# Second chunk of the input staged in its own buffers, cosine angles on ScalarE, and waits reordered at the joint and the tail

### What does this kernel compute?

```python
x = x + ln(attn(ln(x)))          # gated attention, then a feed-forward block
x = x + ln(ffn(ln(x)))

def attn(x):                     # x: (2048, 1024) for each core
    x = ln(x, ln1_w, ln1_b)
    qk, v, gate = silu(x @ Wqk.T + bqk), silu(x @ Wv.T + bv), silu(x @ Wg.T + bg)
    qq, lq, qkk, lk = (rope(qk * gamma[i] + beta[i]) for i in range(4))   # sin and cos of position
    quad = relu(qq @ qkk.T / 64 + bias) ** 2 @ v         # in groups of 64 tokens
    lin = lq @ (lk.T @ v / 2048)
    return ln((gate * (quad + lin)) @ Wo.T + bo, ln2_w, ln2_b)

def ffn(x):                      # W_fc, W_proj rounded to 8 bits, one scale for each matrix
    h = gelu(x @ q8(W_fc).T + b_fc + 2 * (x @ A_fc.T) @ B_fc.T)
    return h @ q8(W_proj).T + b_proj + 2 * (h @ A_proj.T) @ B_proj.T
```

### Which lines change?

The second chunk of x (tiles 4 to 7) gets four buffers of its own, in the upper half of Y, which is not yet used; its four loads no longer wait for the first chunk to be normalised. The loads of tiles 8 to 15 keep their waits. The first two gate weight loads on GpSimd's queue lose their waits for staged tiles and stand behind the third reciprocal root. The cosine's angles are made by ScalarE as absolute values of the turns, where VectorE made them by a comparison and a subtraction, and one of the two cosine tables is made before the first evictions and the other behind them. At the joint, TensorE's wait for all 64 gated tiles ahead of Wo tile 5 goes; ScalarE evicts the first LoRA product ahead of the last layer-norm step's wait; VectorE quantises a fifth W_fc tile in place of a fourth W_proj tile inside the layer-norm steps. At the tail, VectorE makes the second half of the last output tile straight from PSUM, while ScalarE and then VectorE make the first, and the halves are stored in the other order.

```diff
-NP0 = 4
+NP0 = 3
+    STG2 = at("STG2", 4 * 1024, F32, RY + 16 * KB)
+    def x_at(n):
+        if 4 <= n < 8:
+            return STG2[:, (n - 4) * 1024:(n - 3) * 1024]
+        return stg_at(n)
...
             for n in range(NT):
-                if n >= 4:
+                if n >= 8:
                     sp.wait_ge(zdone_s, n - 3)
...
-            for nh in range(2):
+            for nh in (1, 0):
                 cols = slice(nh * 512, (nh + 1) * 512)
-                sp.wait_ge(out_s, NT + nh)
+                sp.wait_ge(out_s, NT + 1 - nh)
...
             rstd(1, 2, 4)
-            g.wait_ge(stg_s[1], 32)
+            rstd(2, 4, 6)
             g.dma_start(out=WB[:, :], in_=wg_h[0]).then_inc(wg_s[0], 16)
-            rstd(2, 4, 6)
+            g.dma_start(out=WC[:, :], in_=wg_h[1]).then_inc(wg_s[1], 16)
             rstd(3, 6, 8)
-            g.wait_ge(stg_s[3], 32)
-            g.dma_start(out=WC[:, :], in_=wg_h[1]).then_inc(wg_s[1], 16)
...
-            pe.wait_ge(gt_s, 64)
             for t in range(5, NT):
                 wo_tile(t)
...
-            for c in range(0, ND, 2):
-                y_out(0, c)
+            a.activation(out=RND, in_=TURN, func=AF.Abs).then_inc(cosa_s, 1)
             a.wait_ge(ms_s, 1)
             a.wait_ge(cosa_s, 1)
-            for sl in (8, 10):
+            def cos_table(sl):
                 a.activation(out=TABv[:, :, sl, :], in_=RND, func=AF.Sin,
                              bias=HPI[:, :], scale=-2 * PI_LO
                              ).then_inc(tab_s, 1)
+            cos_table(8)
+            for c in range(0, ND, 2):
+                y_out(0, c)
+            cos_table(10)
...
+                if i == NT - 1:
+                    a.wait_ge(qs_s, 1)
+                    lora1_out(0)
                 if i < LN_ACT:
                     a.wait_ge(lnv_s, i + 1)
...
-                if i == NT - 1:
-                    a.wait_ge(qs_s, 1)
-                    lora1_out(0)
...
-            def cos_angles():
-                v.wait_ge(ang_s, 3)
-                v.wait_ge(turn_s, 1)
-                v.scalar_tensor_tensor(out=RND, in0=TURN, scalar=0.25,
-                                       in1=TURN, op0=OP.is_ge,
-                                       op1=OP.subtract).then_inc(cosa_s, 1)
...
+            def last_half(ps):
+                t = NT - 1
+                o = (t % 2) * 4
+                at_o = (t % 2) * 1024 + 512
...
+                v.wait_ge(lns_s, LN_ACT + t + 1)
+                v.scalar_tensor_tensor(
+                    out=OUT[:, at_o:at_o + 512], in0=ps[:, 512:1024],
+                    scalar=LA[:, o:o + 1], in1=X2T[:, at_o:at_o + 512],
+                    op0=OP.mult, op1=OP.add).then_inc(dv, k_dv.up())
+                v.wait_ge(dv, k_dv.n)
+                v.wait_ge(lbl_s, 1)
+                v.tensor_scalar(
+                    out=OUT[:, at_o:at_o + 512], in0=OUT[:, at_o:at_o + 512],
+                    scalar1=LB[:, o:o + 1], scalar2=0.0, op0=OP.add,
+                    op1=OP.add).then_inc(out_s, 1)
...
-                if i in (9, 11, 13, 15):
+                if i in (9, 11, 13):
                     quant_pj((i - 9) // 2)
+                elif i == 15:
+                    quant_fc(4)
             n_pj = NP0
             for o1 in range(4, NF):
-                quant_fc(o1)
+                if o1 > 4:
+                    quant_fc(o1)
...
             for t in range(8, NT):
                 final(t, PP[(t - 8 + 2) % 3])
+                if t == NT - 1:
+                    last_half(PP[(t - 8 + 2) % 3])
                 final_add(t)
```

More of the change, by code:

```diff
@@ L283, in build_nc @@
     stg_s = [sm("staged%d" % i) for i in range(4)]
+    x1_s = [sm("second_chunk%d" % i) for i in range(4)]
     wqk_s = sm("ld_wqk")
@@ L338, in build_nc @@
     ofin_s = sm("ffn_ln_out")
+    lbl_s = sm("last_bias")
     dv = sm("dve_step")
@@ L362, in _ @@
             for n in range(NT):
-                if n >= 4:
+                if n >= 8:
                     sp.wait_ge(zdone_s, n - 3)
-                sp.dma_start(out=stg_at(n), in_=x_h[n * 128:(n + 1) * 128, :]
-                             ).then_inc(stg_s[n % 4], 16)
+                sp.dma_start(out=x_at(n), in_=x_h[n * 128:(n + 1) * 128, :]
+                             ).then_inc(x1_s[n - 4] if 4 <= n < 8
+                                        else stg_s[n % 4], 16)
             for i in range(64):
@@ L1180, in final_out @@
                 a.wait_ge(lns_s, LN_ACT + t + 1)
[L1181 to L1184, removed]
+                if t < NT - 1:
+                    a.activation(out=LB[:, o:o + 1], in_=NM[:, o:o + 1],
+                                 func=ident, scale=LA[:, o:o + 1]
+                                 ).then_inc(ab_s, k_ab.up())
+                    a.wait_ge(ab_s, k_ab.n)
+                else:
+                    a.activation(out=LB[:, o:o + 1], in_=NM[:, o:o + 1],
+                                 func=ident, scale=LA[:, o:o + 1]
+                                 ).then_inc(lbl_s, 1)
+                    a.wait_ge(lbl_s, 1)
                 if t >= 2:
                     a.wait_ge(ot_s[t % 2], 16 * (t // 2))
[L1187 to L1193, removed]
+                n = 1024 if t < NT - 1 else 512
+                at_o = (t % 2) * 1024
+                a.activation(out=OUT[:, at_o:at_o + n], in_=ps[:, 0:n],
+                             func=ident, bias=LB[:, o:o + 1],
+                             scale=LA[:, o:o + 1]).then_inc(ofin_s, 1)
             for i in range(NT):
@@ L1243, in x_stats @@
                 for tt in range(t0, t1):
-                    x = stage_wait()
+                    if k == 1:
+                        v.wait_ge(x1_s[tt], 16)
+                        x = x_at(4 + tt)
+                    else:
+                        x = stage_wait()
                     stats(x[:, 0:512], x[:, 512:1024], tt, mv3[:, tt, :])
@@ L1263, in x_norm @@
                     v.tensor_scalar(out=zx_at(4 * k + tt),
-                                    in0=stg_at(4 * k + tt), scalar1=m,
+                                    in0=x_at(4 * k + tt), scalar1=m,
                                     scalar2=RV[:, o + tt:o + tt + 1],
@@ L1482, in ln_step @@
                     v.wait_ge(zev_s, u + 1)
+                    if i == 1:
+                        v.wait_ge(ln2_s, 32)
                     v.tensor_mul(out=z[:, :], in0=z[:, :], in1=LN2W[:, :]
@@ L1523, in final @@
                              ).then_inc(lnv_s, 1)
+            def last_half(ps):
+                t = NT - 1
+                o = (t % 2) * 4
+                at_o = (t % 2) * 1024 + 512
+                v.wait_ge(x2l_s[t % 2], 16 * (t // 2 + 1))
+                v.wait_ge(ot_s[t % 2], 16 * (t // 2))
+                v.wait_ge(lns_s, LN_ACT + t + 1)
[9 more added lines that the diff above has]
+                    op1=OP.add).then_inc(out_s, 1)
             def final_add(t):
                 v.wait_ge(x2l_s[t % 2], 16 * (t // 2 + 1))
[L1527 to L1535, removed]
+                n = 1024 if t < NT - 1 else 512
+                at_o = (t % 2) * 1024
+                v.wait_ge(ofin_s, t + 1)
+                v.tensor_add(out=OUT[:, at_o:at_o + n],
+                             in0=OUT[:, at_o:at_o + n],
+                             in1=X2T[:, at_o:at_o + n]).then_inc(out_s, 1)
             angles()
@@ L1544, in _ @@
                 y_out_vec(0, c)
-            cos_angles()
             v.tensor_single_scalar(out=E16[:, :], in_=PIDX[:, :], scalar=16.0,
@@ L1593, in _ @@
             gated(3, 1, 2)
-            v.wait_ge(ln2_s, 32)
             ln_step(0)
```

### What does the profiler show before the change?

The page is one execution under the profiler, slowest core; times in us unless marked ns, Lnnn a source line. Parts: engine busy times, 40 slices in busy tenths (PEclk is TensorE's granted clock), DMA queues, the critical chain, the costliest instruction groups (busy, mean ns, idle before and its releaser), DMA issues.

```text
span 954.2 us, 13466 instructions; the slowest of 8 cores (950.8 to 954.2 us)
## 1 busy us (share of the span) xinstructions
PE 913.7 (96%) x4790; PEld 419.5 (44%) x4790; DVE 499.7 (52%) x852; ACT 358.4 (38%) x496; POOL 103.6 (11%) x129
## 2 busy tenths in 40 slices
PE   2989999999999999899998999999999999999996
PEld 1445445445445444444433444444444444444442
DVE  7787666706616348888884677314124333112212
ACT  3767644434334314676752323012113332311011
POOL 4210000000000001444440000001000000000000
PEclk9999999999999999999999999999999999999998
DMA  9934667678935592757789889603116443000111
GB/s 203 211 101 137 195 159 196 209 156 183 261 87 172 51 186 68 148 100 133 150 232 221 264 280 275 212 1 133 55 46 166 144 143 111 1 34 34 67 67 45
DMA packets 53634, 134.40 MB, mean 141 GB/s; under 512 B 21568, under 2 KB 22208, under 8 KB 52032
## 3 DMA queue, kind: packets, MB, share of 16 engines
q1 hardware_dynamic: 43104, 97.14, 35.8%
q0 software_dynamic: 10176, 36.26, 18.4%
q10 hardware_dynamic: 288, 0.14, 0.1%
HBM read 136.23 MB, written 12.58 MB: 156 GB/s over the span
## 4 chain that ended last, share of the span: by engine, by line
PE 73%; DVE 15%; DMA 6%; issue 3%; ACT 1%; DVEq 0%; SPq 0%; ACTq 0%; POOLq 0%
PE PP L889 22%; PE PP L849 19%; PE PP L621 10%; PE PP L639 10%; DVE ST L1223 4%; DVE ST L1225 3%; DMA STG<-wfc 3%; PE PP L652 3%; PE PP L671 2%; DMA STG<-x 1%; PE PP L900 1%; DVE STG L1416 1%; DMA WOL<-wo 1%; PE PP L678 1%; DVE ZT L1483 1%
## 5 line engine op out<-in xcount | busy, mean ns | idle before, releaser
L849 PE MATMUL PP<-Y,WB 128*128 128x512 bf16 x1024 | 228.6, 381 | 6.5 <-DVE WB L1420 5.5
L889 PE MATMUL PP<-WPJ,H 128*128 128x512 bf16 x840 | 185.4, 379 | 0.0
L849 PEld LDWEIGHTS PP<-Y,WB 128*128 128x128 bf16 x1024 | 98.0, 98 | 129.0 <-issue 16.9
L1158 ACT ACTIVATE H<-PP,COLS,QS 128x1024 bf16<-128x1024 f32 x64 | 73.6, 1200 | 145.8 <-PE PP L866 145.8
L889 PEld LDWEIGHTS PP<-WPJ,H 128*128 128x128 bf16 x840 | 82.0, 98 | 99.6 <-issue 1.3
L1416 DVE TENSOR_SCALAR STG<-STG,QS 128x1024 f32<-128x1024 f32 x96 | 75.7, 789 | 88.2 <-PE PP L849 57.3
L1223 DVE BATCH_NORM_STATS2 ST<-PP 128x6 f32<-128x512 f32 x31 | 21.5, 693 | 150.0 <-PE PP L911 141.2
L1387 DVE TENSOR_TENSOR U<-PP,U 128x512 bf16<-128x512 f32 x64 | 42.8, 691 | 98.9 <-PE PP L678 82.7
L1370 DVE TENSOR_REDUCE MXP<-STG 128x1 f32<-128x1024 f32 x64 | 75.5, 1211 | 8.4 <-DMA STG<-wfc 4.4
L1025 ACT ACTIVATE U<-PP,COLS 128x512 bf16<-128x512 f32 x64 | 43.8, 685 | 56.2 <-PE PP L639 55.8
L1013 ACT ACTIVATE V<-PP 128x512 bf16<-128x512 f32 x64 | 37.4, 595 | 68.0 <-PE PP L621 68.0
(11 more groups left out here) (164 smaller groups left out, 1050.5 us busy)
## 6 DMA issues: line engine op xcount, KB each, us to landing
STG<-wfc SPq DMA_DIRECT2D x96, 512.0 KB, 5.0
STG<-wpj SPq DMA_DIRECT2D x64, 512.0 KB, 5.8
STG<-x SPq DMA_DIRECT2D x16, 512.0 KB, 8.8
out<-OUT POOLq DMA_DIRECT2D x15, 512.0 KB, 3.3
XB<-x POOLq DMA_DIRECT2D x16, 256.0 KB, 5.8
scr_x<-XB POOLq DMA_DIRECT2D x16, 256.0 KB, 3.3
X2T<-scr_x POOLq DMA_DIRECT2D x16, 256.0 KB, 4.4
WA<-wv POOLq DMA_DIRECT2D x2, 1024.0 KB, 13.3
```

Source lines behind the costliest of these rows:

```text
L849: m = pe.matmul(ps[:, nh * 512:(nh + 1) * 512], WF[:, (o1 % 4) * 1024 + c * 128: (o1 % 4) * 1024 + (c + 1) * 128], y_at(h, c, nh * 512, 51 ...
L889: pe.matmul(ps[:, nh * 512:(nh + 1) * 512], H[:, f * 1024 + i * 128: f * 1024 + (i + 1) * 128], wpj_at(f)[:, nh * 512:(nh + 1) * 512], sta ...
L1158: a.activation(out=H[:, o1 * 1024:(o1 + 1) * 1024], in_=ps[:, :], func=AF.Gelu, bias=BFCC[:, o1:o1 + 1], scale=QS[:, 3:4]).then_inc(hev_s, 1)
```

### What were the times without the change?

| | |
|---|---|
| time, median of 3 runs | 955.55 us (955.09 to 1083.61) |
| the profiled execution's own time | 955.75 us |
| its span, slowest of 8 cores | 954.2 us (cores 950.8 to 954.2) |
| granted TensorE clock | 0.992 to 0.996 |
| TensorE busy with matmuls | 913.7 us, 96% |
| VectorE busy | 499.7 us, 52% |
| ScalarE busy | 358.4 us, 38% |
| GpSimd busy | 103.6 us, 11% |
| chain that ended last | TensorE 73%, VectorE 15%, DMA 6% |

### What did the forecast say?

The prediction took TensorE to bound the kernel, busy 913.7 of 954.2 us. Opening 2.0, joint 4.1 and tail 0.9 us made 7.0 us less, so 948.5 us, range 945.5 to 952.

### Did it help?

Run time stayed within half a per cent, down by 0.36%.

The changed kernel takes 0.9964 of the time before (95% interval 0.9952 to 0.9977). The forecast was 7.0 us less; measured is half of that, about 3.4 us (0.36% of 956.7). The profiled execution took 951.35 us, with a span of 949.8 us on its slowest core; the eight cores lie between 942.2 and 949.8 us, where those of the kernel before lay between 950.8 and 954.2.

A forecast was written before the change was run, and what follows sets the result against it.

The forecast's parts named there:

- the joint: Ahead of and into the feed-forward block: 3.3 + 0.9 + 2.1 less about 2.2 returned, net 4.1 us won.
- the tail: Last output tile: its two evictions, 1.45 us in a row, run beside VectorE's half instead, winning about 0.9 us.
- the opening: Start of the kernel: about 2.8 us of TensorE waits won, less 0.8 us for v weights, net 2.0 us.
- TensorE's wait for all gated tiles: At the joint, ahead of Wo tile 5: the 3.3 us wait goes at once.
- the fifth quantised tile: Of the 5.5 us wait for quantised tiles, 2.1 us is this tile's and goes, as it is ready earlier.
- the wait for the last ZT eviction: At the joint: half of the 3.3 us comes back as this longer wait, shortened again by the earlier LoRA eviction.
- the wait for the second chunk: In the opening: the 1.3 us wait of the second chunk's transposes should go.
- the scores' wait for VectorE's LKT eviction: In the opening: most of this 1.8 us wait should go, with VectorE further ahead.
- the only charge: In the opening: 0.8 us taken off because four more x loads share the DMA engines with the first v weights.
- the other 3.4 us wait for quantised tiles: The rest of the 5.5 us wait for quantised tiles: 3.4 us that belongs elsewhere and stays.

### Why was the prediction half right?

The change makes the kernel 0.9964 as long, and the joint and the tail alone, with the opening as before, give as much: 0.9968. The forecast had 4.1 us from the joint, 0.9 from the tail and 2.0 from the opening. Two of its steps failed. The opening went the other way: on the mean core it became 1.7 us longer. And waits read on one core were added up to the time of the slowest of eight: with the joint and the tail alone the mean core won 5.4 us, where the forecast gave those two 5.0, but the slowest core, which is the time, won only 3.2. The second step is what the time shows: with the opening's loss taken away the kernel took 0.9967 (gate loads put back) or 0.9968 (whole opening as before), no less than with it.

**Joint: right, and larger than said.** TensorE's wait for all gated tiles went (3.3 us on the core that the forecast read, 2.1 on six of eight, 2.4 on the mean core), and so did 2.1 us for the fifth quantised tile, on all eight. The forecast let the wait for the last ZT eviction (ahead of the first feed-forward product) grow to 2.2 us; that term was too large, since it grew from 0.9 to 1.3 or 1.4 us on seven cores and to 2.1 on one. On the mean core the stretch up to the feed-forward block became 3.6 us shorter and the first feed-forward stretch 2.4 us, together 6.0 for the 4.1 forecast. The forecast also left out the clock. In the kernel before, the wait for gated tiles was followed by a stretch at the lower granted clock on five of eight cores, and the wait for the fifth tile on seven; afterwards no core falls to it at either place. Windows of core 4, before and after (columns: length, busy us of five engines, granted clock, DMA share, GB/s):

```profile
380.00:384.00 4.00, 1.90 (x10) 0.73 (x9) 3.79 (x9) 0.02 (x1) 2.09 (x2) 1.00 1.17 204
384.00:388.00 4.00, 4.00 (x13) 1.46 (x12) 3.48 (x9) 2.29 (x6) 0.00 (x0) 0.58 0.74 165
```

```profile
380.00:384.00 4.00, 4.00 (x20) 1.80 (x19) 3.69 (x9) 0.00 (x0) 0.56 (x1) 1.00 1.07 259
384.00:388.00 4.00, 4.00 (x20) 1.81 (x19) 3.59 (x9) 3.20 (x6) 0.88 (x1) 1.00 0.80 213
```

TensorE stood for 2.1 us in the first window of the kernel before and then was granted 0.58 on average in the next four us, 1.2 GHz for most of it; with the wait gone it was granted 2.4 GHz throughout. The Trainium skill, "TensorE: Matmul & The Clock Gate", part 1, says that the gate knows two states, half and full. The trace agrees: two windows of core 3 of the changed kernel further down, which lie wholly inside such a stretch, show 0.50.

**Tail: right in kind, 0.6 us for the 0.9 forecast.** The two halves do run beside each other, but VectorE's half takes two instructions, and the first half's addition now waits behind them. With the joint and the tail alone the tail gave the 0.9 us; the 0.35 us between the two is a longer idle time ahead of VectorE's second instruction (0.53 against 0.18 us), and its cause is open.

**Opening: wrong in sign, the first step that failed.** The forecast took the comparison of 2.28 us off VectorE, let the wait for the second chunk go and most of the scores' wait for VectorE's LKT eviction with it, and put the only charge, 0.8 us, on the first v weights. On the mean core the second chunk's wait did go (2.1 us before, 0.3 after), and the charge was about right (1.0 us, on seven of eight cores; before no core waited there). The scores' wait stayed at 1.3 us. What the forecast never looked at is the two gate weight loads. They lost their waits for landed tiles, which reads as "earlier", but were put behind a root that needs the statistics of tiles 4 and 5. So the first went out later, after some 3 us of idle DMA engines, the second came right behind it, and the third chunk of x landed later beside them. With the two loads moved like that alone, and nothing else changed, the kernel took 1.0032 of the time before and the mean core lost 2.7 us. Every kernel with the loads together had its first linear key-value product at 139.2 to 139.8 us on the mean core; every one with them apart at 136.7 to 137.5. On core 3 of the changed kernel TensorE waited 2.6 us for the third chunk and 2.0 us for the LKT eviction right behind it, and then ran at the lower clock (windows of core 3, columns as above):

```profile
57.00:60.00 3.00, 1.68 (x8) 0.59 (x6) 2.90 (x6) 1.38 (x2) 0.58 (x1) 1.00 0.00 0
60.00:63.00 3.00, 0.61 (x8) 0.46 (x8) 2.90 (x6) 1.19 (x2) 0.00 (x0) 0.86 0.49 75
63.00:66.00 3.00, 2.12 (x12) 1.32 (x13) 2.19 (x6) 1.66 (x3) 0.00 (x0) 0.50 1.04 406
66.00:69.00 3.00, 3.00 (x15) 1.63 (x14) 2.83 (x7) 0.59 (x2) 0.00 (x0) 0.50 0.55 221
69.00:72.00 3.00, 3.00 (x22) 1.60 (x21) 2.79 (x8) 3.00 (x6) 0.00 (x0) 1.00 0.01 3
```

The Trainium skill, "DMA: Bandwidth & Descriptors", section on queues, rings and completion order, says that each DMA engine goes round between the queues that have work. By that, a load on one queue takes time from those on another. The trace fits: on core 3 the third chunk took 17.3 us to land in the changed kernel, with both gate loads issued ahead of it, and 15.3 before, with one ahead and one beside it. That the engines take turns is not itself seen in it.

With the gate loads put back the opening took 136.7 us in one kernel and 137.5 in another, and 137.5 before: the forecast gain of 2.0 us is not there even so. Whether the cosine on ScalarE gave anything is open: the staging of the second chunk without it had 136.7 us, and it was not timed alone.

**The slowest core: the second step that failed.** The forecast summed waits of one core and called it the time. The waits that the change removes at the joint were on all eight cores; the longest of those that are left fall on some cores only, and the slowest of eight pays the worst of them. With the joint and the tail alone the mean core won 5.4 us and the slowest 3.2. The cause is shown in part. Some cores of the changed kernel wait up to 4.2 us for a W_fc tile near 510 us and then run at the lower clock. The forecast said of the other 3.4 us wait for quantised tiles that it "belongs elsewhere and stays". It does stay: it was 3.4 us on core 6 and is 4.2 us on core 4 and 3.3 on core 6. With the gate loads put back and four W_proj loads moved behind the W_fc loads of that stretch, this wait vanished on all cores and the time fell to 0.9932, some 6.5 us less than before. With the gate loads alone put back the time stayed at 0.9967, so those four loads are worth 0.35%, 2.8 us on the slowest core and 2.2 on the mean one. The rest of the gap between the two lies in the opening, which in these kernels the last core leaves 4.6 to 7.8 us after the first; why these cores and not others is open. That a core early out of the opening comes late to its weights fits two of the three early cores of the changed kernel, but with the second chunk's loads put back, cores that left the opening at 138.7 and 140.7 us waited 5.0 and 3.1 us. How much of the 0.9932 the W_proj loads would give without the gate loads put back was not tried.

The forecast started from 955.55 us, and the kernel before took 956.7 in the executions beside the change. That is not why the range was missed: 3.4 us off 955.55 is 952.1, still outside it.

### What carries over to other kernels?

Taking away a wait in front of a load does not make the load earlier if it then stands behind other work on its queue; find what the instruction ahead of it needs, and look for idle slices of the DMA engines. Where the time is that of the slowest of several cores, ask of every wait on how many cores it falls: one that all share is won on all, but what differs between the cores then sets the end (here 5.4 us on the mean core became 3.2 on the slowest). A wait of TensorE costs more than its length when a lower clock follows it, so price both.

### What did the hardware show that was not expected?

A wait of 2.1 us at the joint (core 4 of the kernel before) was followed by a granted clock of 0.58 over the next four us: 4 x (1 - 0.58) = 1.7 us lost on top of the wait. It does not always follow: after the same wait of 2.1 us core 3 was granted 1.00, and so was core 6 after the longest of these waits, 3.3 us; what decides is not shown. The windows behind the waits of core 3 and core 6 (columns as above):

```profile
386.00:390.00 4.00, 4.00 (x20) 1.81 (x19) 3.48 (x10) 3.03 (x6) 0.70 (x1) 1.00 0.45 138
```

```profile
384.00:388.00 4.00, 3.48 (x17) 1.62 (x18) 3.48 (x10) 1.26 (x5) 0.05 (x1) 1.00 1.08 133
```

Waits of 2.6 and 2.0 us close together (core 3 of the changed kernel) were followed by 0.50 over 6 us at least, so 3 us or more on top of 4.6. And eight cores that run one program on data of one size differ by up to 7.6 us in span (942.2 to 949.8), in the changed kernel by when they leave the opening and by who waits for a W_fc tile. Near 500 us the DMA engines of core 6 were fully busy in two kernels that differ in the order of their loads, and moved 123 GB/s in one and 290 in the other.
